# Leaving out the first portions of filler matmuls in two stretches of a transformer kernel on eight cores

**Trace summary.** One profiled execution on the slowest core, in us unless ns is written; L12 is line 12 of the kernel. 1 busy time (PEld: TensorE's weight loads), 2 busy tenths in 40 slices (PEclk: granted clock), 3 DMA queues, 4 the chain that ended last, 5 costly groups with the idle time before them and its releaser, 6 DMA issues.

```text
span 158.2 us, 2669 instructions; the slowest of 8 cores (155.2 to 158.2 us)
## 1 busy us (share of the span) xinstructions
PE 132.4 (84%) x937; PEld 77.3 (49%) x937; DVE 109.4 (69%) x436; ACT 73.2 (46%) x201; POOL 33.4 (21%) x38
## 2 busy tenths in 40 slices
PE   0198799999997899799989909999899964999984
PEld 0134443533344343286434307968584422888573
DVE  0886999912224898748839996576865999466883
ACT  3012454699981311043138903376145991365440
POOL 8200214930000000000019752000003974000000
PEclk9999999999999999999999985799999996599999
DMA  6799980000000000000000000000000000000001
GB/s 107 208 293 343 321 306 30 4 0 0 4 2 0 4 2 0 0 0 0 0 0 4 0 2 0 0 4 0 0 0 4 2 0 0 0 0 4 2 0 33
DMA packets 1837, 6.64 MB, mean 42 GB/s; under 512 B 160, under 2 KB 1056, under 8 KB 1568
## 3 DMA queue, kind: packets, MB, share of 16 engines
q1 hardware_dynamic: 1824, 6.48, 13.7%
HBM read 6.35 MB, written 0.13 MB: 41 GB/s over the span
## 4 chain that ended last, share of the span: by engine, by line
PE 52%; DVE 36%; issue 4%; DMA 4%; ACT 2%; POOL 1%; SPq 0%; DVEq 0%; ACTq 0%
PE bank L392 6%; DVE room L1160 5%; PE bank L500 5%; PE bank L520 4%; PE bank L574 4%; DMA pack_ada<-in_ada 4%; PE bank L313 4%; PE bank L379 3%; PE bank L527 3%; PE bank L553 2%; PE bank L537 2%; PE bank L580 2%; DVE root L1179 2%; PE bank L510 2%; DVE norm_sq L1174 2%
## 5 line engine op out<-in xcount | busy, mean ns | idle before, releaser
L313 PE MATMUL bank<-eye_h 128*128 128x512 f16 x197 | 46.2, 385 | 1.8 <-DVE room L958 1.0
L313 PEld LDWEIGHTS bank<-eye_h 128*128 128x128 f16 x197 | 19.2, 100 | 26.3 <-issue 3.7
L291 POOL TENSOR_TENSOR room<-room,rope_l 128x512 f32<-128x512 f32 x8 | 11.9, 1510 | 75.1 <-ACT room L709 75.1
L685 ACT ACTIVATE room<-bank 128x1024 f32<-128x1024 f32 (+1 forms) x20 | 15.8, 865 | 1.4 <-PE bank L379 1.4
L500 PE MATMUL bank<-pack_eye,room 128*128 128x128 f32 x32 | 7.8, 423 | 8.1 <-DVE room L1196 8.1
L500 PEld LDWEIGHTS bank<-pack_eye,room 128*128 128x128 f32 x32 | 6.6, 225 | 10.0 <-DVE room L1196 9.1
L392 PE MATMUL bank<-room,v_aug 128*32 128x256 f32 (+1 forms) x160 | 10.9, 348 | 0.0
L1160 DVE TENSOR_TENSOR room<-room,rope_l 128x512 f32<-128x512 f32 x8 | 9.4, 1173 | 0.0
L740 ACT ACTIVATE p_loc<-bank,less_max 128x128 f32<-128x128 f32 x24 | 6.4, 398 | 4.8 <-DVE less_max L1201 4.8
L1018 DVE COPY o_raw<-bank 128x256 f32<-128x256 f32 (+1 forms) x5 | 1.9, 372 | 8.9 <-PE bank L392 8.8
L299 POOL TENSOR_TENSOR room<-room 128x512 f32<-128x512 f32 x4 | 6.8, 1724 | 1.7 <-DVE room L1160 1.7
(11 more groups left out here) (248 smaller groups left out, 275.8 us busy)
## 6 DMA issues: line engine op xcount, KB each, us to landing
pack_layer<-in_layer SPq DMA_DIRECT2D x1, 1625.0 KB, 17.5
pack<-in_layer SPq DMA_DIRECT2D x1, 1625.0 KB, 21.3
pack_local<-in_local SPq DMA_DIRECT2D x1, 896.0 KB, 12.4
pack_post<-in_post SPq DMA_DIRECT2D x1, 706.0 KB, 9.9
pack_pre<-in_pre SPq DMA_DIRECT2D x1, 640.0 KB, 7.4
pack_ada<-in_ada SPq DMA_DIRECT2D x1, 387.5 KB, 5.9
x_in<-in_x SPq DMA_DIRECT2D x1, 256.0 KB, 3.1
out<-x_layer SPq DMA_DIRECT2D x2, 64.0 KB, 1.6
```

The costliest lines, as they stand in the source:

```text
L291: pool_v.tensor_tensor(qk_cross[:, t, part].rearrange("p (h a d) -> p h a d", h=LH, a=2), raw[:, :, ::-1, :], rope_l[:, l, 2 + k, t, :].re ...
L313: mm(bk(spare), eye_h[:, :], eye_h[:, :].unsqueeze(1).to_broadcast([P, 4, P]), start=True, stop=True)
L685: ac(probs[:, n % 3, :, 0:width], bank[:, 2 * (n % 2):2 * (n % 2) + 2, 0:width], ACT.Exp, scale=2.0 ** (-2 * EXP_SCALE_BITS) / math.sqrt(H ...
```

**Starting point.**

| what | value |
|---|---|
| time, median of 3 runs | 159.94 us (159.85 to 160.23) |
| span of the profiled execution, slowest core (core 2) | 158.2 us (cores: 155.2 to 158.2) |
| TensorE busy | 132.4 us (84%) |
| VectorE busy | 109.4 us (69%) |
| all fillers, line 313 | 197 matmuls, 46.2 us |
| mean granted TensorE clock | 0.957 on cores 0, 2, 3, 7 (0.956 to 0.957); 0.978 on cores 1, 4, 5, 6 |
| core 2, granted clock | 0.97 in 92 to 94 us, 0.50 in 94 to 100 us |

**Reference program.**

```python
def _L0_cond_ref(x, t_emb, ...):
    ada = t_emb @ w_ada + b_ada                      # six rows: shifts, scales, gates
    ...                                              # normalise, project, attend by head
    attn_out = plin(_from_heads(out_h), w_o, b_o)    # plin(x) = expmap0(logmap0(x) @ w + b)
    attn_t = g_msa * logmap0(attn_out)
    x = mobius_add(residual, expmap0(attn_t))
    residual = x
    xn = layer_norm(logmap0(x))
    xm = expmap0(xn * (1 + sc_mlp) + sh_mlp)
    ff = plin(plin(xm, w_f1, b_f1), w_f2, b_f2)
    ff_t = g_mlp * logmap0(ff)
    return mobius_add(residual, expmap0(ff_t))

for l in range(2):                                   # local layers
    q, k, v = split(shift_token(x) @ wqkv[l])        # l2norm, rotary; windows of 64
    x = x + local_attention(q, k, v) @ wo[l]
    h = layer_norm(shift_token(x)) * lg + lb
    a, g = split(h @ w1[l] + b1[l])
    x = x + (a * gelu(g)) @ w2[l] + b2[l]
```

**Change tried.** In the first stretch the portions of 14 and 24 fillers go, with the wait on `tanh_in` between them; in the second the portions of 8 and 14, with the wait on `a_s`. The last portion of each stretch, with its wait, stays: 24 fillers behind `ln_num` and 8 behind `tanh_in`. No fillers are changed elsewhere. The diff leaves out 60 matmuls by its numbers (14 + 24 + 8 + 14).

```diff
             heads_T(1)
             project(1)
-            stay_awake(IDLE, 14)
-            pe.wait_ge(q["tanh_in"], 1)
-            stay_awake(IDLE, 24)
             pe.wait_ge(q["ln_num"], 2)
             stay_awake(IDLE, 24)
...
             last.then_inc(q["z2_mm"], 1)
-            stay_awake(Z[0], 8)
-            pe.wait_ge(q["a_s"], TQ)
-            stay_awake(Z[0], 14)
             pe.wait_ge(q["tanh_in"], 2)
             stay_awake(Z[0], 8)
```

**After the run.** Run time went up by 1.1%.

The changed kernel takes 162.51 us (median of 5 runs) against 160.18 us for the kernel before; the ratio is 1.0108, 95% interval 1.007 to 1.0147. That is 1.1% slower, about 1.7 us. The ratio leaves out two of the five runs (165.96 and 164.93 us), in which two cores had a lower mean granted clock than the rest and took longer; the other three took 161.72 to 162.51 us, median 161.89.

What follows compares the result with a forecast made beforehand. The prediction took VectorE's chain to set the end of both stretches, with slowed fillers delaying TensorE's work once its clock falls. It summed 159.94 + 1.7 + 1.5 to about 163.1 us, range 160.9 to 165.0.

Steps and rivals of the forecast that it cites:

- Removing fillers takes nothing off the path: Both stretches: fillers have no reader and VectorE's chain sets the end, so leaving them out gains no time.
- The clock falls in the gaps: Both stretches: TensorE's clock can fall to half in idle gaps of about nine and about 4.1 us.
- the shorter gap: Second stretch: about 4.1 us idle from 72.8, close to the 4.22 that brought a fall; may escape it.
- The first term: First stretch: 24 remaining fillers end 2 to 3 us later, less 0.87 slack; transpose delayed 1.1 to 2.1, middle 1.7 us.
- The second term: Second stretch: 8 fillers end 0.9 us late, half-clock token and query matmuls add 0.3 to 1.4; 1.8, weighted to 1.5 us.

**Why the prediction was right, and its two terms too large on most cores.**

**The main cause.** The change makes the kernel 1.1% slower (ratio 1.0108, 1.007 to 1.0147, from three of the five runs; the median of all five is 162.51 against 160.18 us) because TensorE's clock falls to its lower level, 1.2 GHz, in the two gaps that it opens, 9.0 and 4.0 us long. The fillers that stay then run partly at half clock, end after VectorE, and hold up the transpose and the token matmuls behind them. In a second pair of runs, the kernel before and the changed one traced on one chip, this cost 0.72 us in the first stretch and 0.65 us in the second, mean of eight cores; with the fillers in, the clock stayed at 1.00 through both. With only the first stretch cut the kernel took 1.0077 of the time before, with only the second cut 1.0071. With no fillers at all in the two stretches it took 1.0344: the matmuls of the computation then met the low clock themselves.

**Removing fillers takes nothing off the path.** Right. In the kernel before, VectorE came last in both stretches: TensorE waited 0.87 and 0.17 us for it behind the fillers. In the traced pair no section became shorter in the mean when they went.

**The clock falls in the gaps.** Right, and more surely than forecast. The prediction let the shorter gap escape on some cores. With only the second stretch cut, the clock fell on all eight cores, behind a gap of 4.03 us; even a gap of 3.44 us, with 14 fillers out of the first stretch, brought a fall on all eight. A gap of 0.77 us brought none.

**The first term: 1.7 us.** Too large for most cores; in the traced pair it measured 0.72 us (0.48 to 1.00 by core). The step that was mis-sized is the time for which the clock stays low once work resumes. The prediction took 4 to 6 us from one core, core 2, where the clock stayed low for 5.9 us after work resumed in the first local layer. In that same trace four other cores (1, 4, 5, 6) had it back after 2.8 to 3.5 us, behind the same idle time and at the same matmuls, as core 1 shows with TensorE's timeline (work resumed at 96.08 us) and the stretch from 98 us (granted clock 0.61, so back at 1.00 at about 99.6):

```profile
96.08 1.08 PE L500 MATMUL bank<-pack_eye,room 128*128 128x128 f32 x4 [4.22 <-DVE room L1196]
```

```profile
98.00:100.00 2.00, 2.00 (x13) 1.80 (x12) 0.72 (x2) 0.63 (x2) 0.00 (x0) 0.61 0.00 0
```

The fillers behind the new gap show the same spread. On the slowest core of the traced pair the clock was back after 3.3 us (fillers from 62.66, clock 0.50 until 66.0). In the first execution profiled after the change it took 2.7 to 4.1 us on five cores and 5.8 to 6.0 us on three, and on those three the term was 1.8 to 1.9 us, as forecast. The rest of the sum holds: half of 3.3 us is 1.65, less the slack of 0.87 is 0.8, and that core lost 0.58. Why the low clock lasts longer on some cores is not settled by these runs.

**The second term: 1.5 us.** Too large for most cores; in the traced pair it measured 0.65 us. The fillers did end late, 3.42 us for 8 in place of 1.8 us on the slowest core. But there the clock was back at 83.0, before the token matmuls at 83.28, so the further 0.3 to 1.4 us for half-clock token and query matmuls was nothing (15.25 us for that section, 15.24 before). On the three cores with the long low clock in the first execution profiled it was the other way round: the clock fell only during the fillers, the token matmuls lost nothing (13.07 us behind the transpose), and the section behind them took 17.2 us, 1.9 to 2.0 more. With only the second stretch cut, four of the eight cores lost 0.2 to 0.3 us there.

**What the sum left out.** The clock also falls in the two local layers, in the kernel before too. In the traced pair these sections took 0.34 and 0.30 us more in the mean. In the kernel before, the section around the first took 21.7 to 23.2 us, short on four cores and long on four; in the changed kernel it took 22.7 to 22.9 on all eight. So the four short cores lost, while the slowest core, long before, gained 0.26 and 0.14 us in the two sections. In the first execution profiled after the change, three cores missed the second of these falls altogether and took 21.13 us there. So this part can go either way, and no experiment isolated it.

**The result.** 163.1 us was forecast with 160.9 to 165.0, and 162.51 was measured. The direction and the range follow from the mechanism. That the number came so close is partly luck: the forecast was 3.2 us more, by the ratio it is about 1.7. Where the two terms say 3.2 us, most cores lost 0.7 to 1.7 us in the two stretches and the section behind them, and the three with the long low clock 3.6 to 3.7 us. Which core takes longest also hangs on when each reaches the first stretch, which differs by up to 3.3 us between the cores of one execution.

The Trainium skill, page "TensorE: Matmul & The Clock Gate", section "Part 1: The HAM clock gate", says that the low clock is the default and activity releases it; the traces agree, with 0.50 when the fillers start behind nine idle microseconds and 1.00 some time after. It also says that one kernel meets a different number of slow matmuls from run to run; here the same 24 fillers took 6.65 to 8.27 us on different cores of one execution.

**What to carry to other kernels.**

Fillers that keep TensorE's clock up work only if they span the gap: cutting their first part while leaving their last lets the clock fall and then puts slow fillers in front of the real work. Before a filler goes, look at two numbers in its stretch: the idle time that opens (here 3.4 us was enough for a fall, 0.8 us was not) and the slack between the last filler and the work behind it (here 0.87 and 0.17 us), which is all that can hide the slow ones. To size such a loss, read how long the clock stays low on every core of the profile and not on one: here it was 2.7 to 4.2 us on most cores and 5.8 to 6.0 us on some, for the same gap and the same matmuls.

**What the runs showed of the hardware that wasn't expected.**

The low clock can last much longer than the gap that caused it. With no fillers in the two stretches, TensorE of the slowest core was busy for 11.99 of 20 us with f32 matmuls, nearly all of the feed-forward part, and the clock stayed at 0.50 throughout, as it did on three more cores until 88 to 90 us; on the other four of the same execution it rose at about 70 us and fell again at about 77.

A third clock level, 0.81, appeared: on two cores of the first execution profiled after the change from about 90 us, and on most cores of one chip from 87 to 94 us on in the four executions profiled there, where the kernel before took 163.64 us, against 160.18 and 160.79 us in the other sets of runs. The Trainium skill, page "TensorE: Matmul & The Clock Gate", section "Seeing it yourself", knows this level as a peak-current limit, 13/16 of the clock; the 0.81 agrees. What these runs add is that the same program meets it on one chip and not on another: the kernel before shows mean granted clocks of 0.91 or less on four to eight cores in each of 22 runs on the one, and 0.956 to 0.978 on all cores in eight runs on the other. On that other chip, three of four runs of the changed kernel have two cores at means of 0.84 to 0.87, and none of the eight runs of the kernel before; whether the change brings this about was not tested.
